# Layer 1's one-hot of the edge types made on ACT in two passes instead of by one comparison on DVE

### What does this kernel compute?

```python
enh = node_features + 0.1 * query_emb[None, :]
Q, K, V = ...                      # enh @ W + b, each (N, 4, 64)
rel = rel_w[edge_relations]        # edge types 0..63
mod_k = K[src] + 0.2 * rel[:, None, :]
scores = einsum('ehd,ehd->eh', Q[dst], mod_k) / D ** 0.5
ex = exp(scores - segment_max(scores, dst)[dst])
w = ex / segment_sum(ex, dst)[dst]
agg = segment_sum(w[:, :, None] * V[src], dst)
```

### What does the change do?

DVE keeps only `hot_t` and signals it through `hots`. ACT makes `hot_r`: first the distance `|type - lane|` into a new tile `away_r`, then `Relu(1 - distance)`, which is 1 where the type is the lane and 0 elsewhere. It does so two groups ahead, between its scaling of a group and its copy of `ps_h`. TensorE waits for `rel_hots` before the type embeddings and for `hots` before the queries, and SyncE for both readers of a `wide` slot.

```diff
+        away_r = sb("away_r", [RELS, 2, GE], BF16)
...
                     wait_count(sp, s.hots, g - SL + 1)
+                    wait_count(sp, s.rel_aways, g - SL + 1)
...
+                    pe.wait_ge(s.hots, g + 1)
                     wait_count(pe, s.multiplied, g - 1)
...
                 def relations(r, b):
-                    pe.wait_ge(s.hots, g + 1)
+                    pe.wait_ge(s.rel_hots, g + 1)
...
+                def relation_hots(r, b):
+                    g, h = RING * r + b, b % SL
+                    act.wait_ge(wide_in[h], 32 * (RING // SL * r + b // SL + 1))
+                    wait_count(act, s.rel_hots, g - 1)
+                    nc.scalar.activation(away_r[:, b % 2, :], wide[0:RELS, h, 1, :], ACT.Abs, bias=t.minus_lane[0:RELS, 0:1]).then_inc(s.rel_aways, 1)
+                    act.wait_ge(s.rel_aways, g + 1)
+                    wait_count(act, s.rel_ready, g - SL + 1)
+                    nc.scalar.activation(hot_r[:, h, :], away_r[:, b % 2, :], ACT.Relu, bias=t.ones[0:RELS, 0:1], scale=-1.0).then_inc(s.rel_hots, 1)
...
                     if live(r, b, WEIGH_LAG):
                         scale(r, b, WEIGH_LAG)
+                    if live(r, b, -2):
+                        relation_hots(r if b < RING - 2 else r + 1, (b + 2) % RING)
...
-                    ts(hot_t[:, h, :], wide[:, h, 0, :], t.win_lane[:, bass.ds(g, 1)], None, ALU.is_equal)
-                    ts(hot_r[:, h, :], wide[0:RELS, h, 1, :], t.lane[0:RELS, 0:1], None, ALU.is_equal).then_inc(s.hots, 1)
+                    ts(hot_t[:, h, :], wide[:, h, 0, :], t.win_lane[:, bass.ds(g, 1)], None, ALU.is_equal).then_inc(s.hots, 1)
```

More of the change, by code:

```diff
@@ L1079, in layer1_edges @@
         ps_c = psum("ps_c", [P, 512])
-        s = sems("rel_in rel_made set acc_zero at_set hots query_ready rel_ready with_rel multiplied scored turned hot_kept weighed scaled summed kept "
+        s = sems("rel_in rel_made set acc_zero at_set hots rel_aways rel_hots query_ready rel_ready with_rel multiplied scored turned hot_kept weighed scaled summed kept "
                  "chain rows_turned ends_out carried factored maxed turn")
@@ L1223, in step @@
                         nc.scalar.activation(kv[:, slot, :, 0:P], ps_h[:, :, :], ACT.Copy).then_inc(s.hot_kept, 1)
+                relation_hots(0, 0)
+                relation_hots(0, 1)
                 pipeline(act, step)
```

### Where does the old version spend its time?

The page is one execution under the profiler, slowest core; times in us unless marked ns, Lnnn a source line. Parts: engine busy times, 40 slices in busy tenths (PEclk is TensorE's granted clock), DMA queues, the critical chain, the costliest instruction groups (busy, mean ns, idle before and its releaser), DMA issues. The chain is left out here.

```text
span 2226.8 us, 48162 instructions
## 1 busy us (share of the span) xinstructions
PE 1762.7 (79%) x7858; PEld 1227.9 (55%) x7859; DVE 1667.7 (75%) x4901; ACT 1218.5 (55%) x4718; POOL 1156.6 (52%) x1660
## 2 busy tenths in 40 slices
PE   7679898788788735999696778787887878887586
PEld 5456665566566524666342556555555556555343
DVE  1996387767776737999941998888888889897367
ACT  2123487667776635999431365555565565655510
POOL 1000277777777767999301544444454454544172
PEclk8777799979898967999897798988898898988755
DMA  3024256555556616999233665655665566669211
GB/s 103 6 98 174 59 171 169 157 152 158 148 149 147 146 44 194 269 268 271 85 106 117 195 174 155 168 150 167 154 177 157 156 166 153 167 164 137 89 56 46
DMA packets 331362, 324.15 MB, mean 146 GB/s; under 512 B 96936, under 2 KB 290342, under 8 KB 331134
## 3 DMA queue, kind: packets, MB, share of 16 engines
q1 hardware_dynamic: 274942, 154.06, 28.1%
q0 software_dynamic: 56320, 169.13, 25.0%
HBM read 241.72 MB, written 87.98 MB: 148 GB/s over the span
## 5 line engine op out<-in xcount | busy, mean ns | idle before, releaser
L1118 POOL DMA_INDIRECT layer_edges_kv<-keys_and_values,layer_edges_at x440 | 420.2, 955 | 544.0 <-PE layer_edges_ps_s L1162 313.0
L674 POOL DMA_INDIRECT rows_by_src<-layer_edges_row,layer_edges_at x440 | 433.4, 985 | 226.5 <-issue 224.1
L1207 ACT ACTIVATE layer_edges_kv<-layer_edges_kv 128x64 f32<-128x64 f32 x1760 | 440.7, 336 | 0.3
L1162 PE MATMUL layer_edges_ps_s<-layer_edges_kv 128*128 128x264 f32 x880 | 284.3, 452 | 79.1 <-DVE all_acc L1287 67.7
L632 PE MATMUL layer_edges_ps_f<-all_table,layer_edges_hot 128*128 x880 | 278.6, 444 | 50.0 <-ACT layer_edges_row L659 48.5
L1138 PE MATMUL layer_edges_ps_q<-all_table,layer_edges_hot_t 128*128 x880 | 287.8, 456 | 4.6 <-issue 2.5
L1223 ACT ACTIVATE layer_edges_kv<-layer_edges_ps_h 128x256 f32<-128x256 f32 x220 | 83.1, 378 | 351.4 <-PE layer_edges_ps_h L1154 287.1
L764 PE MATMUL layer_sum_ps<-layer_sum_rhs,layer_sum_hot 128*128 128x260 f32 x880 | 220.6, 409 | 57.6 <-POOL layer_sum_rhs L732 57.6
L625 PE MATMUL layer_edges_ps_a<-all_table,layer_edges_hot 128*128 128x100 f32 x880 | 214.0, 379 | 54.0 <-DVE layer_edges_terms L562 43.0
L1162 PEld LDWEIGHTS layer_edges_ps_s<-layer_edges_kv 128*128 128x128 f32 x880 | 171.2, 216 | 130.4 <-issue 81.3
L632 PEld LDWEIGHTS layer_edges_ps_f<-all_table,layer_edges_hot 128*128 128x128 f32 x880 | 175.5, 217 | 105.9 <-issue 84.3
(11 more groups left out here) (280 smaller groups left out, 2968.2 us busy)
## 6 DMA issues: line engine op xcount, KB each, us to landing
layer_sum_rin<-rows_by_src SPq DMA_DIRECT2D x220, 264.0 KB, 3.2
layer_edges_wide<-edge_rows SPq DMA_DIRECT2D x220, 128.0 KB
layer_edges_wide<-edge_rows SPq DMA_DIRECT2D x220, 64.0 KB
rows_by_src<-prepare_neutral SPq DMA_DIRECT2D x50, 264.0 KB
rows_by_src<-layer_edges_row,layer_edges_at POOLq DMA_INDIRECT x440
layer_edges_kv<-keys_and_values,layer_edges_at POOLq DMA_INDIRECT x440, 4.0
layer_edges_wide<-edge_rows SPq DMA_DIRECT2D x220, 32.0 KB
layer_edges_edge<-edge_records SPq DMA_DIRECT2D x220, 8.0 KB
```

Source lines behind the costliest of these rows:

```text
L674: pool.indirect_dma_start(t.rows_dram, bass.IndirectOffsetOnAxis(ap=at[:, b, q:q + 1], axis=0), row[:, b, q, :], None, bounds_check=NROWS - 1,
L1118: pool.indirect_dma_start(kv[:, b, q, 0:KVROW], None, t.both_dram, bass.IndirectOffsetOnAxis(ap=at[:, b // BATCH, b % BATCH * TPG + q:b % ...
L1162: last = mm(ps_s[slot % 2][:, 0:SLOTW - D], kv[:, slot, q, 0:P], kv[:, slot, q, D:SLOTW], start=q == 0, stop=q == TPG - 1)
L1207: last = nc.scalar.activation(v, v, ACT.Copy, scale=kv[:, slot, q, WT + h:WT + h + 1])
```

### How fast was the old version?

| what | value |
|---|---|
| time, median of 3 runs | 2227.32 us (2225.16 to 2228.4) |
| profiled execution: time, span | 2228.63 us, 2226.8 us |
| granted TensorE clock over the span | 0.851 |
| layer 1's pass over the edges, first to last `hot_r` | 1218.0 to 2055.8 us |
| in 1330 to 2060 us: TensorE matmuls busy | 595.48 us of 730, granted clock 0.88 |
| in 1330 to 2060 us: DVE busy | 631.32 us |
| in 1330 to 2060 us: ACT busy | 429.09 us |
| in 1330 to 2060 us: GpSimd busy | 353.25 us |

### Did it help?

New time over old: 0.9852, so faster.

The changed kernel takes 2194.62 us (median of 4 runs, 2191.97 to 2198.66) against 2227.86 us before (also a median of 4 runs, one more than were known ahead of the prediction). The ratio is 0.9852, 95% interval 0.9837 to 0.9868, so it is about 33 us faster. The profiled execution of the changed kernel spans 2189.8 us against 2226.8 us.

What follows compares the result with a forecast made beforehand. DVE was taken as layer 1's fullest engine (631 of 730 us), with ACT setting the short steps. Per batch, +1.8 and -1.5 us gave +0.3, some +6 us over 22 batches: 2233 us, range 2192 to 2272.

Steps and rivals of the forecast that it cites:

- steps 5 to 7: Short groups of a ten-group batch in layer 1's pass, said to be set by ACT: about +0.6 us each, +1.8.
- ACT's step: ACT's time per group in layer 1's pass, said to grow from about 2.3 us to 3.3 us.
- DVE's relief: Type one-hot taken off DVE in layer 1's pass: 293 ns a group, at most 64 us if all on the path.
- DVE's gain in the chain steps: Steps 8 and 1 to 4 of a batch let ACT catch up and keep about 5 x 0.29 = -1.5 us.
- The steps counted as even, 9 and 0: Two groups of each ten-group batch in layer 1's pass, said to neither gain nor lose time.
- The other side named in the prediction: ACT's lead of a step over DVE swallows the excess; about half of 64 us appears, near 2195 us; faster 0.38.
- The sum that was forecast: Layer 1's pass: +0.3 us a batch, some +6 us over 22 batches, close to no change and rather slower.

### Why was the prediction wrong, and what the measured time is made of?

**Main cause.** DVE set the pace of every step of layer 1's pass, and the comparison held a slot of 0.20 us in each of 220 groups. Without that comparison, and with nobody doing its work, the kernel took 41 us less than before (ratio 0.9814). With a second comparison added it took 42 us more. ACT's two passes, added to the kernel before with DVE's work left in place, changed nothing that the times resolve (ratio 0.9991, 0.9973 to 1.0009). The change joins the two: 33 us faster, 41 less the 6 to 8 that ACT now costs. About half of this cost stands where the program's loop turns, every 20 groups: at eight such turns DVE idled 20.2 us where nobody made the one-hot and 23.6 us in the changed kernel. Why ACT's work lengthens them stays open.

**The step that failed** was the statement that steps 5 to 7 of a batch of ten groups, the short ones behind the chain for the maxima, "are then set by ACT: about +0.6 us each, +1.8". These steps became shorter, from 2.70, 3.10 and 2.70 us to 2.52, 2.91 and 2.52, together -0.55 us instead of +1.8. ACT does need longer than DVE in them, 3.12 us a group. But the comparison of the two periods assumes that ACT stands on DVE's heels, and it ran ahead: before, at the tightest place of a batch ACT's copy came 5.84 us (median) ahead of the multiplication that depends on it, on a path that takes 3.19 us where nothing else delays it. This 2.65 us of lead absorbs the excess of 0.60, 0.21 and 0.60 us, and the longer chain steps (3.94 to 6.09 us) build it up again. After the change 0.54 us is left at the tightest place. A third ACT pass a group uses that up: DVE then waits 6.5 us for TensorE's queries and 7.3 us for the chain's rows, where the changed kernel's profile names neither wait, and the kernel takes 2217.3 us. No run took the lead away with ACT's work unchanged, so its part rests on these distances and on the run with the third pass.

**ACT's step** was put at 3.3 us and measures 3.12. The sum took the instructions' durations, 2.0 us for the scaling and 517 and 508 ns for the passes. But the first pass starts 1.90 us after the scaling (1605.65 to 1607.55) and the copy 0.41 us after the second pass (1608.09 to 1608.50), since neighbouring activations overlap. The Trainium skill, "ScalarE: Activation LUTs", section "What ACT_TABLE_LOAD costs", says that back-to-back ACTIVATEs overlap by about 93 ns. The trace agrees: two independent passes of 0.50 us in the kernel with three start 0.40 us apart.

**DVE's relief** was put at 293 ns a group, 64 us in all. It was 0.20 us a group and at most 44 us, for the same reason: mean duration is not the distance between starts. The Trainium skill, "Perfetto Trace Analysis", section "Optimizing Scalar/DVE Operations", says that part of an instruction's latency overlaps with the next instruction; here 0.27 us of duration took 0.19 to 0.20 us of DVE's time.

**DVE's gain in the chain steps**, put at 0.29 us in each of steps 1 to 4 and 8, was right in kind. Steps 1 to 4 gave 0.17 to 0.20 us each, and step 8 gave 0.54 and 0.19 in turn. The steps counted as even, 9 and 0, gave 0.19 and 0.24 instead. Only the turn of the program's loop, in every second step 9, gave nothing.

**The other side named in the prediction** was that ACT's lead of a step swallows the short excess, near 2195 us. That is the mechanism that acted. Its time met the measured 2194.6 us by luck: it halved a relief put at 64 us, whereas the relief was 41 us and four fifths of it arrived. The sum that was forecast came to 6 us slower, on the other side of no change.

### What carries over to other kernels?

Where two engines run the same groups in turn, comparing their times per group is not enough: measure the distance from the slower engine's result to the instruction that needs it, take off the length of the path between, and see how much lead there is and where longer steps refill it. Price an instruction on a full engine by the distance between starts, not by its duration. Work moved to an engine with idle time over the whole pass can be nearly free even where its short steps look too full, but the rest of the lead is then spent: one more pass of 0.5 us a group took back about half of the gain.

### What did the runs show of the hardware that was not expected?

The mean granted clock of TensorE, between its levels of 1.2 and 2.4 GHz, rose with the waits for ACT: from 1500 to 1700 us it was 0.89 before, 0.93 in the changed kernel and 0.96 with a third ACT pass, although the last is slower than the changed kernel. It was 0.91 with ACT's passes added and no gain in time, and 0.89 with the type one-hot made by nobody, where the gain was largest. So the clock did not make the gain; that is read from these comparisons, and no run changed the clock alone. What in TensorE's rhythm raises it was not tried.
